# Work moved at the joints between the stages of a vision tower: loads of rows, takes of rows, copies of class rows, orders of engines

### What is the reference?

```python
h = tok(x)                      # 3 levels of Haar analysis, gates from dot products, 3 levels of synthesis
h = concat([cls_tok, h])        # 257 rows an image
h = h + attn0(layernorm(h))     # 16 heads of 16, rotary, no softmax: (q k^T) v, then Wo
h = h + moe(layernorm(h))       # 8 experts, top 1, capacity 322: scatter rows to slots, two products
                                # with an exact Gelu between, rows gathered back, times the top score
h = h + attn1(layernorm(h))     # 8 heads of 64, causal softmax with a relative bias, then Wo + bo
h = h + ffn(layernorm(h))       # 1024 wide, values rounded to 1/256, piecewise-linear Gelu
```

### What does the change do?

All joints between stages are touched:

- Tokenizer: on TensorE the inverse transform (`unhaar3`) goes ahead of the class row's key and value product; the low part of the biases moves behind on GpSimd and ScalarE. Three small tiles now lie in memory of `toeplitz`.
- First attention: its last program itself asks for the rows of the first two experts, once all scatters have landed; the tiles `xe` become permanent. One `flip` product goes behind the last `ranks_of`.
- Experts: the gathers of the first image's rows are no longer issued at the end of the experts' block but at the start of the next.
- Second attention: `per_image` is written out as straight code for each image. Takes of rows go two an image, at c = 1 and 2, for the image two ahead, with `deviations` for each image. Gathers and the first norm's steps on GpSimd are put in another order; three memsets go behind the low parts of the first rows.
- Last image: the statistics of the second pair of images, and the parts of the first pair's rows, move from c = 2 to c = 3; the class row's transposes go ahead of the last `weighted`.
- Feed-forward: the copies of the class rows (`class_rows_out`) go ahead of that step's other work on ScalarE.

```diff
+        xrows = [sb(f"xe_{i}", [P, MT, D]) for i in range(2)]
+        xe = [a[0:MR, :, :] for a in xrows]
...
-                low_part(nc.gpsimd, braw[0:1, :], brow[0:1, :], blow[:, :]).then_inc(c["low"], 1)
                 pool.wait_ge(c["aggr"], 1)
...
                 nc.gpsimd.tensor_tensor(d1[:, :, 0, :], d1[:, :, 0, :], rep(f1[:, 0, :, 0], 2, P), ALU.mult).then_inc(s["scaled"], 1)
+                low_part(nc.gpsimd, braw[0:1, :], brow[0:1, :], blow[:, :]).then_inc(c["low"], 1)
...
                 ins.then_inc(c["qc_ps"], 1)
+                pe.wait_ge(s["c3_scaled"], 1)
+                nc.tensor.matmul(bank[0][0:64, :], mat("unhaar3", 64), c3[:, :, :, :], start=True, stop=True).then_inc(s["un3_ps"], 1)
                 for k in range(KD):
                     ins = nc.tensor.matmul(bank[5][0:1, :], xct0[:, k, 0:1], wqkv[:, k, D:3 * D], start=(k == 0), stop=(k == KD - 1))
                 ins.then_inc(c["kvc_ps"], 1)
-                pe.wait_ge(s["c3_scaled"], 1)
-                nc.tensor.matmul(bank[0][0:64, :], mat("unhaar3", 64), c3[:, :, :, :], start=True, stop=True).then_inc(s["un3_ps"], 1)
...
-        def per_image(eng, body):
-
-            body(0, 0, True, False)
-            with eng.Fori(0, B // 2 - 1) as pair:
-                body(pair * 2 + 1, 1, False, False)
-                body(pair * 2 + 2, 0, False, False)
-            body(B - 1, (B - 1) % 2, False, True)
+        def per_image(body):
+
+            for b in range(B):
+                body(b, b % 2, b == 0, b == B - 1)
...
+                sp.wait_ge(s["scattered"], 16 * NTC)
+                for e in range(2):
+                    sp.dma_start(xe[e][:, :, :], buf[e * CAP:e * CAP + MT * MR, :].rearrange("(t p) d -> p t d", p=MR)).then_inc(xe_in[e], 16)
...
+                ranks_of(B - 1)
                 flip(3)
-                ranks_of(B - 1)
...
-                load_rows(0, 0)
                 sp.dma_start(b1rows[:, :], dram["L0_ffn_b1"].rearrange("e (m p) -> (e m) p", p=P)).then_inc(s["b1_in"], 16)
-                load_rows(1, 1)
...
                 per_expert(pool, expert)
-                pool.wait_ge(in_order, 16 * 4 * TPB)
-                for slot in range(2):
-                    pool.wait_ge(y_out[slot], 32 * (E // 2 + 1))
-                for t in range(TPB):
-                    fetch(t)
...
+                for t in range(TPB):
+                    fetch(t)
                 nc.gpsimd.indirect_dma_start(xcls[:, :], None, ybuf[:, :], bass.IndirectOffsetOnAxis(back_cls[:, 0:1].bitcast(U32), 0)).then_inc(gath[NT], 16)
-                for t in range(TPB, 2 * TPB):
-                    fetch(t)
-                pool.wait_ge(g["minus"], 1)
-                picked(0, minus[:, 0:1])
                 pool.wait_ge(g["nh"], 1)
...
-                for t in range(2 * TPB, 4 * TPB):
+                pool.wait_ge(g["minus"], 1)
+                picked(0, minus[:, 0:1])
+                for t in range(TPB, 3 * TPB):
                     fetch(t)
                 deviations(3, TPB, 2 * TPB)
...
-                for t in range(4 * TPB, NT):
+                for t in range(3 * TPB, NT):
                     fetch(t)
...
+                    if b + 2 < B:
+                        deviations(b + 4, TPB * (b + 2), TPB * (b + 3))
                     if first:
-                        deviations(4, 2 * TPB, NT)
...
-                for a in (och, ocl):
-                    nc.vector.memset(a[:, :].bitcast(F32), 0.0).then_inc(g["oc_zero"], 1)
-                nc.vector.memset(bias_in[:, :], 0.0).then_inc(f["b_zero"], 1)
-
                 rows_low(0, 0)
...
                 ins.then_inc(g["xctl"], 1)
+                for a in (och, ocl):
+                    nc.vector.memset(a[:, :].bitcast(F32), 0.0).then_inc(g["oc_zero"], 1)
+                nc.vector.memset(bias_in[:, :], 0.0).then_inc(f["b_zero"], 1)
                 take(TPB)
...
-                    elif c == 2:
-                        statistics3(dve, 1)
+                    elif c == KI - 1:
                         rows_low3(dve, 0)
-                    else:
                         normalise3(dve, 1)
...
-                        if first:
-                            for t in range(2 * TPB + 3 * c, 2 * TPB + 3 * c + 3):
-                                take(t)
+                        if b + 2 < B and 1 <= c <= TPB:
+                            take(TPB * (b + 2) + c - 1)
                         if last:
                             if c == KI - 1:
+                                statistics3(dve, 1)
                                 out_low(b, slot, c)
                             beside_last(c)
...
-                        if last and c == 2:
+                        if last and c == 3:
                             rows_high3(act, 0)
-                        if last and c == 3:
                             act.wait_ge(f["xc_ps"], 1)
...
-                        weighted(b, slot, c, first)
                         if last and c == 3:
-                            pe.wait_ge(f["xl"], 1)
+                            pe.wait_ge(s["smax"], H1 * B)
                             pe.wait_ge(f["xc"], 1)
...
+                        weighted(b, slot, c, first)
...
+                    if c == CLS_AT:
+                        class_rows_out()
                     if c < N_ROWS:
                         round_in(Chunk(c))
...
-                    if c == CLS_AT:
-                        class_rows_out()
```

More of the change, by code:

```diff
@@ L197, in vit_tower_kernel @@
         buf_zeroed = sem("buf_zeroed")
+        xe_in = [sem(f"xe_in{i}") for i in range(2)]
         l0_in = sem("l0_in")
@@ L280, in vit_tower_kernel @@
         picks = sb("picks", [3 * JG, JG + 3], scope=tok)
-        own = sb("own", [3 * JG, 3, B, JG], scope=tok)
-        owna = sb("owna", [JG, B, JG], scope=tok)
+        own = toeplitz[0:3 * JG, 4:6, :].rearrange("p h n -> p (h n)")[:, 0:3 * B * JG].rearrange("p (l b j) -> p l b j", l=3, b=B)
+        owna = toeplitz[0:JG, 6, 0:B * JG].rearrange("p (b j) -> p b j", b=B)
         sums = sb("sums", [3 * JG, 3, B], scope=tok)
         dots = sb("dots", [P, 80], scope=tok)
-        lev = sb("lev", [P, 4, 3 * B * 3], scope=tok)
+        lev = toeplitz[:, 7, 0:4 * 72].rearrange("p (i n) -> p i n", i=4)
         red = sb("red", [P, 3, 3 * B], scope=tok)
@@ L544, in _ @@
                 high(nc.scalar, mats[:, MATS["ones"][0]:MATS["ones"][0] + 3 * P].rearrange("p (i n) -> p i n", i=3), counters[:, :, :]).then_inc(c["brow"], 1)
-                act.wait_ge(c["low"], 3)
-                high(nc.scalar, blow[:, :], brow[32:33, :]).then_inc(c["brow"], 1)
                 act.wait_ge(s["logit_done"], 1)
@@ L556, in _ @@
                     nc.scalar.mul(lh2[:, g, :, :].rearrange("p b j -> p (b j)"), kvbank[:, g, :], 0.25).then_inc(s["un2_done"], 1)
+                act.wait_ge(c["low"], 3)
+                high(nc.scalar, blow[:, :], brow[32:33, :]).then_inc(c["brow"], 1)
                 act.wait_ge(c["kvc"], 1)
@@ L1194, in vit_tower_kernel @@
         b2b = sb("b2b", [P, E, D], scope=scope)
-        xe = [sb(f"xe_{i}", [MR, MT, D], scope=scope) for i in range(2)]
         w1h.append(sb("w1h1", [P, KD, F], F32R, scope=scope))
@@ L1209, in vit_tower_kernel @@
         s = {n: sem("e_" + n) for n in names}
-        xe_in = [sem(f"xe_in{i}") for i in range(2)]
         y_out = [sem(f"y_out{i}") for i in range(2)]
@@ L1500, in vit_tower_kernel @@
         rstdc2 = sb("rstdc2", [B, 1], scope=scope)
-        xc2 = sb("xc2", [B, D], scope=scope)
+        xc2 = xrows[0][0:B, TPB, :]
         x2cth = sb("x2cth", [P, KD, B], F32R, scope=scope)
@@ L1508, in vit_tower_kernel @@
         minus = sb("minus", [P, B], scope=scope)
-        hcb2 = sb("hcb2", [B, D], scope=scope)
+        hcb2 = xrows[1][0:B, TPB, :]
         g = {n: sem("g_" + n) for n in "h2 h2c stat statc aggr aggrc var rstd nh minus xc xct_ps xct xctl oc_ps oc oc_zero och ocl oct_ps oct oo_ps hcb hcls".split()}
-        xn2 = [sb(f"xn2_{i}", [P, TPB, D], scope=scope) for i in range(2)]
+        xn2 = [a[:, 0:TPB, :] for a in xrows]
         x2h = [sb(f"x2h_{i}", [P, KD, EVEN], F32R, scope=scope) for i in range(2)]
@@ L1627, in image @@
                         low_part(nc.gpsimd, w1[:, :, :], up_w[0], up_w[1]).then_inc(f["w_low"], 1)
-                per_image(pool, image)
+                per_image(image)
             @block.vector
@@ L1766, in beside_last @@
                         dve.wait_ge(f["xch"], 1)
-                        low_part(nc.vector, kvbank[:, 0, 0:KD * B].rearrange("p (k b) -> p k b", k=KD), x3ch[:, :, :], x3cl[:, :, :]).then_inc(f["xcl"], 1)
+                        low_part(nc.vector, bank[1][:, 0:KD * B].rearrange("p (k b) -> p k b", k=KD), x3ch[:, :, :], x3cl[:, :, :]).then_inc(f["xcl"], 1)
                 def image(b, slot, first, last):
@@ L1781, in image @@
                                 dve.wait_ge(s["x2t_ps"], b)
-                                dve.wait_ge(g["rstd"], 4)
-                                dve.wait_ge(g["aggr"], NT)
```

(27 more changed lines are left out.)

### What does the profiler show before the change?

One profiled execution on the slowest core, in us unless ns is written; L12 is line 12 of the kernel. 1 busy time (PEld: TensorE's weight loads), 2 busy tenths in 40 slices (PEclk: granted clock), 3 DMA queues, 4 the chain that ended last, 5 costly groups with the idle time before them and its releaser, 6 DMA issues. The chain is left out here.

```text
span 732.4 us, 11755 instructions
## 1 busy us (share of the span) xinstructions
PE 622.6 (85%) x3814; PEld 506.3 (69%) x3814; DVE 488.5 (67%) x1439; ACT 322.7 (44%) x742; POOL 186.8 (26%) x175
## 2 busy tenths in 40 slices
PE   1645899999749999999348879999999868999997
PEld 1403677777529999999336667788777655888785
DVE  4575677677524455556448957777677758799786
ACT  0321344333424555555125345555555536556463
POOL 2443112212413465555346040000010130030000
PEclk9855899999859999999859989999999988999999
DMA  8006700000139555554112000000000000000001
GB/s 287 1 0 237 232 1 2 29 15 16 44 118 242 159 157 172 166 186 147 62 51 58 1 1 2 1 0 0 0 0 0 1 1 0 1 1 29 30 2 57
DMA packets 33377, 45.95 MB, mean 63 GB/s; under 512 B 3858, under 2 KB 26756, under 8 KB 33208
## 3 DMA queue, kind: packets, MB, share of 16 engines
q1 hardware_dynamic: 31736, 41.23, 18.2%
q0 software_dynamic: 1600, 4.21, 1.8%
HBM read 33.80 MB, written 9.50 MB: 59 GB/s over the span
## 5 line engine op out<-in xcount | busy, mean ns | idle before, releaser
L1835 ACT ACTIVATE prob<-sx,low 128x129 f32<-128x129 f32 (+1 forms) x128 | 56.8, 446 | 49.0 <-DVE low L1658 49.0
L1360 ACT ACTIVATE hraw<-kvbank,b1t 128x324 f32<-128x324 f32 x64 | 34.1, 532 | 52.4 <-PE kvbank L227 46.8
L225 PE MATMUL vkbank<-w2h,htl 128*108 128x256 f32 x192 | 54.3, 283 | 0.0
L1658 DVE CUSTOM_DVE_ANT_0 sx<-bank,toeplitz 128x129 f32<-128x129 f32 (+1 forms) x128 | 38.4, 355 | 23.3 <-issue 18.4
L226 PE MATMUL vkbank<-w2l,hth 128*108 128x256 f32 x192 | 53.8, 280 | 0.0
L227 PE MATMUL vkbank<-w2h,hth 128*108 128x256 f32 x192 | 53.8, 280 | 0.0
L220 POOL TENSOR_TENSOR w1l<-w,w1h 128x2048 fp32r<-128x2048 f32 x7 | 32.3, 4615 | 71.2 <-ACT w1h L217 71.2
L225 PE MATMUL kvbank<-xeh,w1l 128*128 128x324 f32 x128 | 42.9, 335 | 3.0 <-DVE xel L220 1.6
L2228 ACT ACTIVATE hq<-kvbank,shift 128x512 f32<-128x512 f32 x32 | 22.0, 687 | 50.9 <-PE kvbank L227 50.4
L217 DVE CAST hth<-hraw 128x324 fp32r<-128x324 f32 x64 | 33.8, 537 | 12.5 <-ACT hraw L1360 11.3
L226 PE MATMUL kvbank<-xel,w1h 128*128 128x324 f32 x128 | 40.5, 317 | 0.0
(11 more groups left out here) (467 smaller groups left out, 1936.6 us busy)
## 6 DMA issues: line engine op xcount, KB each, us to landing
w<-in_L_ffn_W SPq DMA_DIRECT2D x16, 1024.0 KB, 8.2
xe<-expert_in SPq DMA_DIRECT2D x8, 324.0 KB
expert_in<-zrow SPq DMA_DIRECT2D x10, 256.0 KB
xrow<-in_x SPq DMA_DIRECT2D x2, 1024.0 KB, 7.1
xrow<-hrow SPq DMA_DIRECT2D x4, 512.0 KB
w<-in_L_ffn_w SPq DMA_DIRECT2D x2, 1024.0 KB, 8.8
out<-xrow SPq DMA_DIRECT2D x8, 256.0 KB
expert_out<-ys SPq DMA_DIRECT2D x8, 216.0 KB
```

The source lines that it names most:

```text
L225: nc.tensor.matmul(to, wl, xh, start=start, stop=False)
L1360: nc.scalar.activation(hraw[:, m % RING, :], kvbank[:, m % 2, 0:MT * MR], ACT.Gelu, bias=b1t[:, bass.ds(e * KF + m, 1)]).then_inc(s["gelu" ...
L1658: ins = nc.vector.tensor_tensor_reduce(sx[i][:, at:at + n], bank[1 + i][:, at:at + n], toeplitz[:, h, at:at + n], -0.125, 3e38, ALU.add, A ...
L1835: ins = nc.scalar.activation(prob[:, h, at:at + n], sx[i][:, at:at + n], ACT.Exp, bias=low[:, i, t:t + 1], scale=-1.0, accum_out=total[slo ...
```

### How long did it take before?

| what | us |
|---|---|
| median of 3 runs (729.98 to 732.32) | 730.4 |
| the profiled execution's own time | 734.19 |
| its span in the profile | 732.4 |
| busy: TensorE / VectorE / ScalarE / GpSimd | 622.6 / 488.5 / 322.7 / 186.8 |
| TensorE's clock in the profiled execution, share of full speed, mean | 0.92 |
| TensorE busy in 350 to 360, 360 to 370 and 370 to 380 us | 5.11, 0.00, 3.25 |
| TensorE busy in 580 to 590 and 590 to 600 us | 5.18, 6.82 |
| one take: product and sum, statistics, their join | 0.46, 0.43, 0.18 |

### What happened to the run time?

The edit saved 3.0% of the run time.

The kernel after takes 708.69 us (median of 4 runs, 706.87 to 710.5) against 730.19 us before (median of 4): a ratio of 0.9699, 95% interval 0.9667 to 0.9731. That is 21.5 us less. The two profiled executions lie at the far ends (734.19 us, above all four runs of before, and 706.87 us, the lowest of after), so their traces show 27.7 us between their spans, some 6 us more than the medians.

What follows compares the result with a forecast made beforehand. TensorE was taken to bound the second attention, and to sit idle and then run at a lower clock at the joints. Terms: 11 - 2 + 1.5 + 2.5 + 2 + 1.5 + 2 = 18.5 us, so 712 us, range 704 to 721.

Steps and rivals of the forecast that it cites:

- Takes: Second attention's first image: without twelve takes on VectorE, TensorE gains 11 us; six images getting takes give back 2 us.
- Straight code instead of the loop: Second attention: the loop over images, unrolled, was counted as nothing.
- The experts' first rows asked for by the attention's program: Ahead of the experts: TensorE waits 8.70 us for first rows; asking for them earlier gains about 2.5 us.
- The joint ahead of the second attention: First gather behind the barrier loses 0.5 us; statistics not queued behind gathers, memsets off x2l's path: gain about 2 us.
- Copies of the class rows ahead of two Gelus: Last stage: copies start at 614.71 us behind two Gelus; putting them ahead gains about 2 us.
- Last image: Odd statistics leave the path to pt, on which TensorE waits 2.79 us: gain about 1.5 us.
- Tokenizer: Inverse transform swapped ahead of the class row's 3.57 us product; VectorE then waits a little: gain about 1.5 us.
- The way to a slower kernel: Takes delay full images by 12.8 us, straight code holds six images some 3 us each: about 740 us; slower 0.05.

### Why was the prediction right, and where its steps missed?

The forecast was 712 us with a range of 704 to 721; 708.69 us was measured. **The main cause of the gain is the takes: VectorE no longer does twelve of them in the first image of the second attention.** With only the takes put back into the first image the kernel took 718.7 us, 10.0 more (some 6.6 by the ratios to the kernel before, 0.979 and 0.9699, as each was measured beside it); with the takes (and straight code) alone put into the kernel before it took 719.58 us, against 730.62 with straight code alone, 11.0 us less. The traces show the mechanism: from the second attention's first product to its first residual the kernel before takes 57.14 us, with TensorE busy 5.46 and 5.14 of 10 us beside a VectorE at up to 9.03; after it takes 44.43 us. In three traces with all twelve takes in the first image that stretch took 54.67 to 57.82 us, in three without 44.43 to 46.31. The rest of the gain is shared by three joints and the straight code.

That the total came within 3.3 us of the forecast is in part luck. Two joints forecast at 3.0 us gave nothing, while straight code, forecast at nothing, gave some 2.8 us and three other joints some 4.8 us more than forecast.

Point by point:

- Takes, forecast 11 us gained in the first image and 2 given back in the six images that get two each. The mechanism was right, both sizes were somewhat low: the first stretch gave 10.0 us (takes added to straight code) to 13.4 us (takes taken back out), and each image with two takes became 0.69 us longer (23.92 against 23.23), so six give back some 4.2 us, an estimate from those five. VectorE has slack on average, and yet a third of the 2.14 us shows; why, no run tells. What was moved includes GpSimd's step of deviations, which for twelve tiles took 2.31 us and behind which VectorE started after 1.33 us of idle time; its share of the 10 to 13.4 us is not separated.
- Straight code instead of the loop, counted as nothing. This step failed: alone it makes the kernel faster, a ratio of 0.9962 with an interval of 0.9934 to 0.9989, and an image 0.50 us shorter (23.73 to 23.23). The page before had the evidence: 18.4 us of idle time before VectorE's scores that ended by "issue", by no other engine. In straight code none of it ends so, and the idle time before the scores is 19.5 us instead of 23.3. What in the loop cost the time is not shown. Since straight code gave 0.50 us and the takes took 0.69, the images of the kernel after look almost unchanged (23.94 us), and the trace of the whole change alone would have hidden both.
- The experts' first rows asked for by the attention's program, forecast 2.5 us: 3.4 us. The step was right in kind and small in size. TensorE's wait for them went from 8.70 to 4.61 us; the load now runs beside the end of one program and the start of the next. In the three traces with this joint moved the stretch took 8.5 to 8.7 us, in the three without 11.6 to 11.9.
- The joint ahead of the second attention, forecast 2 us with 0.5 lost on the late gathers: 4.5 us (23.35 to 18.88). The step that failed is the loss. In the kernel before, GpSimd waited for the experts' stores, issued two gathers (363.13 to 365.43 us) and only then came to the barrier; the new program started 10.8 us after the stores were issued (356.87 to 367.68). After, it starts 5.8 us behind them (348.56 to 354.39), so that the first take comes 11.4 us after the last product (346.55 to 357.93), where it came 13.0 us after it (354.83 to 367.84): a gain of 1.6 us in the place of a loss. The rest, from the first take to the first product, gave 2.8 us (10.34 to 7.50): the statistics that no longer queue behind gathers and the memsets behind x2l, which were not tested apart.
- Copies of the class rows ahead of two Gelus, forecast 2 us: TensorE's wait of 3.05 us for them is gone, and the feed-forward stage takes 126.67 instead of 130.07 us, 3.4 less (126.0 to 126.7 us in three traces with the copies ahead, 129.6 to 130.1 in three without). The wait was read rightly; the clock behind it is the likely rest, not tested by itself: before, the stretch from 610 to 620 us ran at 0.75, and the six products behind the wait took 0.63 us each, where they take 0.39 to 0.40 after.
- Last image, forecast 1.5 us: -0.2. This step failed. The last product with pt is released sooner (a wait of 0.58 instead of 2.79 us), but VectorE's next instruction on that path, a normalising step of a quarter of 1.39 us, then starts just behind a long instruction of GpSimd and is held until that ends: it takes 4.57 us, and TensorE stands idle 4.70 us ahead of the feed-forward stage. In the kernel before, only the tail of that instruction had been met (2.43 us for four steps). With GpSimd's instruction moved ahead of its deviations the four steps took 1.39 us, TensorE's idle time 1.86 us, and the stretch to the feed-forward stage became 2.84 us shorter. It took 45.95 us after the change, 44.68 and 45.29 with straight code and none of the joints, and 43.11 so: the joint cost 0.7 to 1.3 us, and without the hold it gives 1.6 to 2.2, about what was forecast.
- Tokenizer, forecast 1.5 us: 0.13. This step failed too. The inverse transform does start 3.3 us earlier (36.51 against 39.83 us), but the two sums of VectorE behind it, of 0.42 and 0.41 us, run into two instructions of GpSimd and take 1.65 and 2.56. The second of these, the low part of the biases, was moved there by the change. In its old place it had held an earlier sum of VectorE (2.30 us instead of 0.21), so that the hold was moved and not removed. With it put back, the second sum took 0.41 us and the earlier one 2.30, and the scaling behind them started no sooner (43.40 against 43.29 us). The first attention's program then started 1.16 us earlier all the same, as TensorE's next four products took 1.98 instead of 3.43 us at a higher clock. What the joint gives with both sums free is not shown.
- The way to a slower kernel, the takes delaying the full images by all their 12.8 us and straight code holding up each image by some 3 us: about a third of the one, and the opposite of the other.

The gains do not add up to the last microsecond: the sum of the pieces (about 10.5 for the takes, 2.8 for straight code, 3.4, 4.5 and 3.4 for the joints) is 24.6 us against 21.5 measured, where the 10.5 and 2.8 us come from runs of another time than the 21.5. Executions of one kernel differ by 3 to 6 us, and the first attention alone, where little was changed, took 143.5 to 147.1 us in the traces.

### What carries over to other kernels?

Work that is needed over several rounds should be done round by round as long as the engine has slack in each; when it is piled into the first round, that engine sets the pace and the round grows by almost the whole pile, and a clock that drops behind a starved TensorE adds to it: in the kernel before it fell from 1.00 to 0.83 in the 10 us behind those in which TensorE was busy for 5.46. Before an instruction is moved earlier on a path, look at what GpSimd does at the place where it will then land: an order that frees the path can put it under a long GpSimd instruction and lose all it won. Before GpSimd's instruction is moved, look at what VectorE does at its new place and at its old one. And idle time that the profile puts down to "issue" in a loop can hide a cost that straight code removes, here 0.50 us of an image's 23.73; it is worth reading even where the loop seems bound by another engine.

### What did the runs show of the hardware?

Some of VectorE's instructions are held whole by a GpSimd instruction that runs at the time: a normalising step of 128 x 256 (its one tile and its scalars in SBUF) took 4.57 us and ended 0.15 us after GpSimd's subtraction of 4.54 us; sums of two SBUF tiles of 64 x 256 took 1.65 and 2.56 us instead of some 0.4. Others ran during the same GpSimd instruction, when it stood earlier, at their usual length: four row statistics (one input from SBUF) in 1.39 us, two subtractions (one of their inputs in PSUM, where TensorE's products land, here the tile kvbank) in 1.28 us. The Trainium skill, page "SBUF — State Buffer", section "Who interferes with whom", states the rule: an instruction of VectorE with two SBUF inputs contends with a GpSimd instruction that reads SBUF, one in a two-port mode contends with GpSimd, and of the two that want the shared pair of ports "the other **fully blocks** (not throttle)"; the first to issue gets it. The trace agrees, if the normalising step is taken for one in such a mode: it and the sums of two SBUF tiles wait to the end of GpSimd's instruction, and the statistics and the subtractions from PSUM do not. Not each such product of VectorE was held: beside GpSimd's product of 4.68 us (35.82 to 40.50 us), which later held the two sums, one of two SBUF tiles that had begun 0.05 us ahead of it took 0.68 us, and two of 128 x 1024 right behind that one took 2.35 us together, where such instructions take 1.20 us each in the same trace with GpSimd idle.

TensorE's clock in the first attention was not the same in each execution: from 60 to 80 us its mean, between the two levels 0.50 (1.2 GHz) and 1.00 (2.4 GHz), was 0.59 in two of six traces and 0.70 to 0.73 in the others, and the stretch from that program's start to its last scatter took 147 us in the first two and 143.5 to 144.6 in the others. This is as large as a joint's gain, so a single pair of traces overstates or hides one.
